# Routed rows stored twice side by side, and one store per pair of tiles, in a two-layer convolution, attention and mixture-of-experts kernel

**Profile.** The page is one execution under the profiler, slowest core; times in us unless marked ns, Lnnn a source line. Parts: engine busy times, 40 slices in busy tenths (PEclk is TensorE's granted clock), DMA queues, the critical chain, the costliest instruction groups (busy, mean ns, idle before and its releaser), DMA issues.

```text
span 1002.2 us, 10464 instructions
## 1 busy us (share of the span) xinstructions
PE 615.2 (61%) x3032; PEld 447.7 (45%) x3032; DVE 570.4 (57%) x1034; ACT 318.6 (32%) x520; POOL 466.8 (47%) x364
## 2 busy tenths in 40 slices
PE   1585868568667666554248888873776734555511
PEld 0354546446455444443136566552565633433300
DVE  3358597996775858685435656653656543323311
ACT  1425343304442615100035454552313202322300
POOL 0067789797858596898500000005667430000065
PEclk9878778658686767555569999996778856556555
DMA  6254353531645323420044554510000003343311
GB/s 254 57 132 99 94 127 84 160 103 41 156 117 126 109 71 88 99 63 0 15 163 147 172 168 144 167 49 17 14 18 19 13 9 96 90 108 85 81 34 35
DMA packets 79927, 90.75 MB, mean 91 GB/s; under 512 B 54782, under 2 KB 60158, under 8 KB 79870
## 3 DMA queue, kind: packets, MB, share of 16 engines
q1 hardware_dynamic: 75328, 84.68, 31.3%
q0 software_dynamic: 4096, 4.20, 1.8%
q10 hardware_dynamic: 446, 1.20, 0.3%
HBM read 37.67 MB, written 14.61 MB: 52 GB/s over the span
## 4 chain that ended last, share of the span: by engine, by line
issue 25%; PE 22%; POOL 21%; DVE 13%; SPq 8%; ACT 7%; DMA 4%; POOLq 0%; DVEq 0%; ACTq 0%
POOL sb_acc L1342 9%; POOL sb_yg L1373 5%; POOL xs L1354 4%; SPq L408 3%; PE ps_pa L476 2%; DVE sb_prod L1074 2%; PE ps_t L511 2%; PE ps_t L578 2%; PE ps_pb L596 2%; DVE sb_hats L1151 2%; PE ps_c L469 2%; ACT sb_hats L851 2%; PE ps_c L497 2%; POOL sb_rs L1381 1%; SPq L404 1%
## 5 line engine op out<-in xcount | busy, mean ns | idle before, releaser
L1342 POOL TENSOR_TENSOR sb_acc<-sb_acc,sb_prod 128x1024 f32<-128x1024 f32 x128 | 301.6, 2383 | 54.0 <-DVE sb_prod L1074 53.5
L1373 POOL DMA_INDIRECT sb_yg<-ys,sb_jdx x64 | 61.5, 960 | 325.1 <-DMA ys<-sb_yt 307.1
L1074 DVE TENSOR_TENSOR sb_prod<-ps_t,sb_hy 128x1024 f32<-128x1024 f32 x128 | 153.6, 1216 | 60.6 <-PE ps_t L511 37.6
L511 PE MATMUL ps_t<-sb_vbd,sb_hx 128*128 128x256 f32 x576 | 139.7, 389 | 76.1 <-DVE sb_prod L1074 68.4
L511 PEld LDWEIGHTS ps_t<-sb_vbd,sb_hx 128*128 128x128 f32 x576 | 109.5, 267 | 107.8 <-DVE sb_prod L1074 78.2
L1354 POOL DMA_INDIRECT xs<-sb_xr,sb_idx x64 | 63.9, 998 | 24.0 <-issue 15.4
L1204 DVE TENSOR_TENSOR sb_hid<-ps_t,sb_hid 114x512 f32<-114x512 f32 x69 | 46.5, 687 | 44.6 <-ACT sb_hid L872 40.9
L497 PE MATMUL ps_c<-sb_dwT,sb_omx 128*128 128x256 f32 x144 | 54.6, 537 | 22.5 <-DVE sb_hats L1060 18.9
L872 ACT ACTIVATE sb_hid<-ps_t 114x512 f32<-114x512 f32 x69 | 41.1, 598 | 46.1 <-PE ps_t L579 46.1
L497 PEld LDWEIGHTS ps_c<-sb_dwT,sb_omx 128*128 128x128 f32 x144 | 36.2, 268 | 32.0 <-issue 26.0
L476 PE MATMUL ps_pa<-sb_ypad,sb_diag 128*64 128x256 f32 x96 | 37.1, 566 | 9.9 <-ACT sb_yrep L778 9.9
(11 more groups left out here) (253 smaller groups left out, 1332.3 us busy)
## 6 DMA issues: line engine op xcount, KB each, us to landing
sb_hx<-sb_hats SPq DMA_DIRECT2D x384, 96.0 KB, 2.2
sb_acc<-in_wcat SPq DMA_DIRECT2D x16, 876.0 KB, 4.5
xs<-sb_x3t SPq DMA_DIRECT2D x16, 512.0 KB, 4.4
sb_yrep<-in_wcat SPq DMA_DIRECT2D x7, 876.0 KB, 4.5
sb_nt<-xs SPq DMA_DIRECT2D x64, 64.0 KB, 2.0
ys<-sb_yt SPq DMA_DIRECT2D x55, 64.0 KB, 2.0
sb_acc<-in_ucat SPq DMA_DIRECT2D x22, 160.0 KB, 2.3
sb_xt<-xs SPq DMA_DIRECT2D x46, 64.0 KB, 2.0
```

The costliest lines, as they stand in the source:

```text
L511: last = mm(tb[u % 2][:, j * 256:(j + 1) * 256], hx[q % 3][:, j, o:o + P], vbd[n % 2][:, j * 256:(j + 1) * 256], start=True, stop=True)
L1074: v.tensor_tensor(o.rearrange("p (g c q) -> p g c q", g=G, q=H), tb[u % 2][:, :].rearrange("p (g c q) -> p g c q", g=G, q=H), w, ALU.mult) ...
L1342: g.tensor_tensor(acc[n % 2][:, t, :], acc[n % 2][:, t, :], prod[a % 3][:, :], ALU.add).then_inc(s_pool_acc, 1)
L1373: g.indirect_dma_start(out=yg[b][:, t, z, :], out_offset=None, in_=ys[0:NJT[m] * TILE, :], in_offset=bass.IndirectOffsetOnAxis(ap=jdx[m][: ...
```

**Starting point.**

| what | us |
|---|---|
| median of 3 runs (lowest, highest) | 1004.68 (1004.22, 1006.19) |
| profiled execution: time, span | 1004.01, 1002.2 |
| convolution stage, about 0 to 498: PE, DVE, POOL busy | 309.2, 338.0, 348.9 |
| first expert stage, 498 to 678: PE, DVE, ACT busy | 136.8, 101.1, 86.4 |
| attention stage, 678 to 826: PE, DVE, POOL busy | 93.5, 79.1, 84.4 |
| second expert stage, 826 to 956: PE, DVE, ACT busy | 70.6, 44.2, 37.2 |
| last gathers and output, 956 to 1002: POOL busy | 30.3 |
| one normalised half image of the second routing (L1025, 128x64), median | 0.308 |

**Reference program.**

```python
x = x + _L0_conv_ref(_ln_c(x), ...)      # deformable 3x3 convolution, 8 groups
t = _to_tokens(x)
t = t + _L0_ffn_ref(_ln_t(t), ...)       # 8 experts, hidden 682, top 2
x = _from_tokens(t, x)
x = x + _L1_conv_ref(_ln_c(x), ...)      # linear attention, 8 heads of 32
t = _to_tokens(x)
t = t + _L1_ffn_ref(_ln_t(t), ...)       # 16 experts, hidden 128, top 2

def _L1_ffn_ref(x, gate_w, gate_b, w1, w2, w3):
    probs = jax.nn.softmax(jnp.einsum('bsd,de->bse', x, gate_w) + gate_b, axis=-1)
    top_probs, top_idx = jax.lax.top_k(probs, 2)
    top_probs = top_probs / jnp.sum(top_probs, axis=-1, keepdims=True)
    dispatch = jnp.sum(jax.nn.one_hot(top_idx, n_experts) * top_probs[..., None], axis=-2)
    hidden = _silu(jnp.einsum('bsd,edh->bseh', x, w1)) * jnp.einsum('bsd,edh->bseh', x, w2)
    expert_out = jnp.einsum('bseh,eho->bseo', hidden, w3)
    return jnp.einsum('bseo,bse->bso', expert_out, dispatch)
```

**Patch.** A row of `xs` grows from 64 to 128 floats and holds the token's 64 channels twice. The normalisation writes both copies into `xr` (the source is read twice by its access pattern), a scatter moves 512 instead of 256 bytes per row, and a tile's rows are loaded in one transfer instead of two. Zeroing `xs` takes two transfers of 512 KB per expert instead of one. The results of a unit, `yt`, are laid out as (tile, half, channel), and one transfer stores both tiles. The order strings change for all engines, in the convolution stage as well as in both routings.

```diff
-        xs = nc.dram_tensor("xs", (E1 * CAP, C), f32).ap()
+        xs = nc.dram_tensor("xs", (E1 * CAP, 2 * C), f32).ap()
-        xr = [sb(f"xr{b}", [P, TT, C]) for b in range(4)]
+        xr = [sb(f"xr{b}", [P, TT, 2 * C]) for b in range(4)]
-        xt = [sb(f"xt{b}", [P, TT, 2, C]) for b in range(LB)]
+        xt = [sb(f"xt{b}", [P, TT, 2 * C]) for b in range(LB)]
-        yt = [sb(f"yt{b}", [P, TT, 2 * C]) for b in range(2)]
+        yt = [sb(f"yt{b}", [P, 2, TT, C]) for b in range(2)]
-        nt = [sb(f"nt{b}", [P, 2, TT, 2, C]) for b in range(LB)]
+        nt = [sb(f"nt{b}", [P, 2, TT, 2 * C]) for b in range(LB)]
 # zeros(g)
-                sp.dma_start(xs[g * CAP:(g + 1) * CAP, :].rearrange("(p r) c -> p (r c)", p=P), zero[:, :]).then_inc(s_zero, 16)
+                for h in range(2):
+                    rows = xs[(2 * g + h) * CAP // 2:(2 * g + h + 1) * CAP // 2, :]
+                    sp.dma_start(rows.rearrange("(p r) c -> p (r c)", p=P), zero[:, :]).then_inc(s_zero, 16)
 # load(j)
-                for d in range(2):
-                    sp.dma_start(xt[b][:, :, d, :], rows).then_inc(s_ldx[b], 16)
+                sp.dma_start(xt[b][:, :, :], rows).then_inc(s_ldx[b], 16)
 # nload(i), for each of the two tiles a
-                    for d in range(2):
-                        sp.dma_start(nt[b][:, a, :, d, :], rows).then_inc(s_ldx[b], 16)
+                    sp.dma_start(nt[b][:, a, :, :], rows).then_inc(s_ldx[b], 16)
 # nout(i) on SyncE
-                for a in range(2):
-                    sp.dma_start(ys[(2 * i + a) * TILE:(2 * i + a + 1) * TILE, :].rearrange("(t p) c -> p t c", p=P),
-                                 yt[i % 2][:, :, a * C:(a + 1) * C]).then_inc(s_stn[i % 2], 16)
+                sp.dma_start(ys[2 * i * TILE:2 * (i + 1) * TILE, :].rearrange("(t p) c -> p t c", p=P),
+                             yt[i % 2][:, :, :, :].rearrange("p a t c -> p (a t) c")).then_inc(s_stn[i % 2], 16)
 # norm(n, j) on VectorE
-                    last = v.tensor_scalar(dst[:, t, :], src[:, t, :], mv[j][:, t, 0:1], rs[j][:, t:t + 1], ALU.subtract, ALU.mult)
+                    o, x = dst[:, t, :], src[:, t, :]
+                    if j % 2:
+                        o, x = o.rearrange("p (d c) -> p d c", d=2), V(x, [[0, 2], [1, C]])
+                    last = v.tensor_scalar(o, x, mv[j][:, t, 0:1], rs[j][:, t:t + 1], ALU.subtract, ALU.mult)
 # nout(i) on VectorE
-                v.tensor_copy(yt[b][:, :, :], cc[:, 0:2 * P].rearrange("p (t c) -> p t c", t=TT)).then_inc(s_dve_nt, 1)
+                v.tensor_copy(yt[b][:, :, :, :].rearrange("p a t c -> p t a c"), cc[:, 0:2 * P].rearrange("p (t a c) -> p t a c", t=TT, a=2)).then_inc(s_dve_nt, 1)
 # WEAVE["sp"]
-        zzzzzzzzaa aaaapaaaaz zaapzzpaaa zzpaaazzpp ppaaaaaaxx xxxdxdxdxd xdxdxdxdxd xdxdxdxdxd xdxdxdxdxd xddddxxxxx xxxddddxxx
-        xddddxxxxd dddxddddhh hhhhhh
+        zzzzzzzzaa aaaapaaaaz zpaazzpaaa zzpaaazzap pppaaaaaxx xxxdxdxdxd xdxdxdxdxd xdxdxdxdxd xdxdxdxdxd xddddxxxxx dxxddxdxxx
+        ddxxddxddx dxxdddddhh hhhhhh
```

More of the change, by code:

```diff
@@ L39 @@
     "sp": """
[L40 to L41 removed]
+        zzzzzzzzaa aaaapaaaaz zpaazzpaaa zzpaaazzap pppaaaaaxx xxxdxdxdxd xdxdxdxdxd xdxdxdxdxd xdxdxdxdxd xddddxxxxx dxxddxdxxx
+        ddxddxxddx dxxdddddhh hhhhhh
         """,
     "pe": """
[L44 removed]
@@ L45 @@
-        pttattptpt tpttttttpp ttapttapap ttaaataaaa aptatttata atttpptpat attaaapaaa aapttatpat taatttttaa taaataaaaa ttaptptapt
-        ptpaatttpt tttttaataa ataaaaatta ttpaptptat tptpttpttt tttttttttt ppttptttpp ttptttttpp ppppxxuudd uxuduudddx dududduxud
+        aaaaaaaaaa aaaaattttt atattaaata aaaattattt atttaatttt ttaaptaaap aaaaapttat ttapttptaa ptttttaatt taaataaaaa ptaptttapt
+        tattptpttp ttattatatt taaapaaaaa ptattpttat ptpatattpt ttttttatap taaapaaaaa pttatttapt tptaaptttt atatttaaap aaaaaptatt
@@ L47 @@
+        patptpattt pttttattta tatttaaapa aaaaptattp ttatptpatt tptttttttt ptpttpttpp ttptttttpp ppppxxuudd uxuduuddxd dududduxud
         udduxddudu dduxududdu xddududdux ududduxddu dudduxudud duxddududd uxududduxd dududduxud udduxddudu dduxududdu xddududdux
         ududduxddu dudduxudud duxddududd uxududdudu duddduddhe eeeehoeeoe ooorroohro eeeererhoe reoeooorro ohroeeeere rhoereoeoo
-        orroohroee eererhoere oeooorroor orrrxuxddu xdduxdduxd uxuxuddddd ddxuxduxux udddddddxu xduxuxuddd ddddxuddhh hhhhhh
+        orroohroee eererhoere oeooorroor orrrxxuxdu duddxdduxd xduuxdddud dxdxuxduud ddxduxdddx uuxddduddx dxuuddddhh hhhhhh
@@ L55 @@
-        xxduxxuxxu dddxxuxxdu xxuxxudddx xuxxduxxux xudddxxxud hhhhhhhh
+        uduuxxuudx xuuduuxxuu dxxuuxuduu dheeeeheoo oorroheeee rrheoooorr oheeeerrhe oooorrohee eerrheoooo rrorrxxxxu xxduudxxdu
+        xxdxxuuxxd dudxxxxuxx duudxxduxx dxxuuxxddu dxxxxuxudd hhhhhhhh
         """,
     "dve": """
-        aaaaaaaaat taatattttt tttaaaatat atattttaat ttatptttpt apttaaapta tatapttpaa pttatttttp tttattaaap atatapttpt atpttptptt
-        ttpttptapt aptttpttpp tataaatata tatpaatpat ptttpttapa aaptapatat ttaattattt tpattaaapt apaptatptt tptpttaatt attttttapa
@@ L60 @@
-        aatapatapt tpttpttptp attttttttt ttpttptptt ptpttptptt tttphppppp pxxxuuxxuu xxduuuduxx uudxxuuudu xxuudxxuuu duxxuudxxu
+        aaaaaaaaat taatattttt tttataaata tatattttaa ttaptttpta pttaaaptat atapttaapt ttaptttttp ttataaapta atapttptta pttptptata
+        ttttptttap ttaaaptaap tatptttptp tttaattatp tttptaptta aaptatatap ttptaaptat ttttpttapa aaptaaptat ptttptpttt aattattttp
+        tttapttaaa ptaaptatpt ttaptptttt ttptttptpt ptpttptptt tttphppppp pxxxuuxxuu xxduuuduxx uudxxuuudu xxuudxxuuu duxxuudxxu
@@ L61 @@
         uuduxxuudx xuuuduxxuu dxxuuuduxx uudxxuuudu xxuudxxuuu duxxuudxxu uuduxxuudx xuuuduxxuu dxxxuxuuud udhhheehhh eeeooerhhr
-        oorhorrorh heerheerre rooerhhroo rhorrorhhe erheerrero oerhhroorh orrorhheer heerrerooe rroororror rrrrxxxuxx duxxduxxux
-        xuxxuxxdud ddxxuxxuxx uxxdudddxx uxxuxxuxxd udddxxxdxu dhhhhhhhh
+        oorhorrorh heerheerre rooerhhroo rhorrorhhe erheerrero oerhhroorh orrorhheer heerrerooe rroororror rrrrxxxxxu xxududxxdu
+        xxxxduuxxd udxxxxuxxd uudxxdudxx xxduuxxdud xxxxxduxud dhhhhhhhh
@@ L64 @@
         """,
     "pool": """
-        ttaatttttt ttttttttta tttttttttp tttttptpta ttttttttts tttttptttp tptttttttt tapttttptt ptttsttttt satptttttp ptstttattt
-        tttttttptt ptpttttatt tttttttstt ptttptpttt tttttttttt tttptttptp ttttttttss pppshhhhhh hrhhhrrrrh hhrrrrhhhr rrrhhhrrrr
+        ttaatttttt tttttttttt atttttttpt ttttpttapt ttttttttst tttptttptp ttattttttt ttstttpttt ptpttttatt ttttttstpt ttttptptat
+        tttttttstp tttptptttt tatttttttt tstttptttp tptttttttt tttptttptp ttttttttss pppshhhhhh hrhhhrrrrh hhrrrrhhhr rrrhhhrrrr
@@ L395, in mout @@
                 sp.wait_ge(s_dve_yt, j + 1)
-                sp.dma_start(ys[j * TILE:(j + 1) * TILE, :].rearrange("(t p) c -> p t c", p=P), yt[j % 2][:, :, 0:C]).then_inc(s_sty[j % 2], 16)
+                sp.dma_start(ys[j * TILE:(j + 1) * TILE, :].rearrange("(t p) c -> p t c", p=P), yt[j % 2][:, 0, :, :]).then_inc(s_sty[j % 2], 16)
             def nload(i):
@@ L537, in xf_channels @@
                     pe.wait_ge(s_act_x1, n + 1)
-                to_channels(bank_of(n, m), xr[n % 4]).then_inc(s_pe_xf[m], 1)
+                to_channels(bank_of(n, m), xr[n % 4][:, :, 0:C]).then_inc(s_pe_xf[m], 1)
             def logits(n, m):
@@ L560, in mx_channels @@
                 b = j % LB
-                pe.wait_ge(s_ldx[b], 32 * (j // LB + 1))
+                pe.wait_ge(s_ldx[b], 16 * (j // LB + 1))
                 if j:
@@ L564, in mx_channels @@
                 for t in range(TT):
-                    last = tr(ca[:, t * P:(t + 1) * P], xt[b][:, t, :, :].rearrange("p d c -> p (d c)"), ident[:, :])
+                    last = tr(ca[:, t * P:(t + 1) * P], xt[b][:, t, :], ident[:, :])
                 last.then_inc(s_pe_mx, 1)
@@ L693, in nx_channels @@
                 b = i % LB
-                pe.wait_ge(s_ldx[b], 32 * loads(b) + 64 * (i // LB + 1))
+                pe.wait_ge(s_ldx[b], 16 * loads(b) + 32 * (i // LB + 1))
                 if i:
@@ L698, in nx_channels @@
                     for t in range(TT):
-                        last = tr(ca[:, a * TILE + t * P:a * TILE + (t + 1) * P], nt[b][:, a, t, :, :].rearrange("p d c -> p (d c)"),
+                        last = tr(ca[:, a * TILE + t * P:a * TILE + (t + 1) * P], nt[b][:, a, t, :],
                                   ident[:, :])
@@ L1210, in mout @@
                     dve.wait_ge(s_sty[b], 16 * (j // 2))
-                v.tensor_copy(yt[b][:, :, 0:C], cc[:, 0:TT * C].rearrange("p (t c) -> p t c", t=TT)).then_inc(s_dve_yt, 1)
+                v.tensor_copy(yt[b][:, 0, :, :], cc[:, 0:TT * C].rearrange("p (t c) -> p t c", t=TT)).then_inc(s_dve_yt, 1)
             def clear_rows():
@@ L1345, in scatter @@
                 if n == 0:
-                    pool.wait_ge(s_zero, 16 * (E0, E1)[m])
+                    pool.wait_ge(s_zero, 32 * (E0, E1)[m])
```

(4 more changed lines are left out.)

5 lines of the change are left out of this document (2 added, 3 removed).

**Effect.** Run time went down by 5.5%.

The kernel after takes 949.73 us (median of 4 runs, 948.81 to 950.15), the kernel before in the same job 1005.43 us (1004.22 to 1006.71). The ratio is 0.9445, with a 95% interval from 0.9428 to 0.9461: 55.7 us less, where about 22 were forecast. The profiled execution after has a span of 947.7 us.

What follows compares the result with a forecast made beforehand. The prediction took the second expert stage as bound by SyncE issuing transfers; savings of 22 to 29 us, less costs for zeroing and normalisation, gave net about 22 us less: 982 us, range 970 to 994.

Steps and rivals of the forecast that it cites:

- bound by SyncE issuing transfers: Second expert stage: SyncE's issuing, not moving or computing, sets the pace; one unit's loads start 5.54 us after the last one's.
- convolution stage's order: Convolution stage: no gain forecast; moved steps with doubled zeroing might cost 3 to 4 us per image, about 1012 us.
- row loads, one per tile: Second expert stage: two row loads fewer per unit save about 1.0 us each unit, 16 us over 16 units.
- one store per unit: Second expert stage: the merged store saves at most 0.47 us; twelve lie ahead of the last loads, so 3 to 5 us.
- order of the second expert stage: Second expert stage: stores spread between loads give back 3 to 8 us of the 10 to 14 us that three bursts wait.
- doubled zeroing, wider scatters: Start and convolution stage: eight more zeroing transfers at the start and eight later cost 0 to 3 us.
- second normalisation: Attention chain: writing twice as much costs an estimated 0.1 us more each, 1 to 2 us in all.
- TensorE's 4.4 us per unit: Second expert stage: TensorE's 70.6 us over 16 units, just under SyncE's new 5 us, so it does not stop the gain.

**Why the prediction was wrong.**

The prediction was 22 us less with a range of 970 to 994 us; measured were 55.7 us less. Its mechanism for the second expert stage, a stage bound by SyncE issuing transfers, held. It put nothing down as gain for the new order of the convolution stage, which was worth 24 us, and it under-sized the gain from the second expert stage's order.

The main cause of the measured outcome is that two stages, not one, got faster: the second expert stage by 31.6 us (127.8 to 96.2) and the convolution stage by 23.3 us (502.2 to 478.9). From the kernel before to the kernel after, each of these has one part more than the last: 1005.7, with the second expert stage's order 994.4, with the merged store 990.7, with the row loads 974.3, with the convolution stage's order 949.7 us. The steps compare medians of different jobs, whose kernels before differ by up to 1.5 us.

| term | forecast | measured | by which kernels |
|---|---|---|---|
| row loads, one per tile (with zeroing and wider rows) | 16 | 16.4; 16.9 in the old order | 990.7 to 974.3; 1006.3 to 989.4 |
| one store per unit | 3 to 5 | 3.7 with stores spread; 0.6 in bursts, inside the interval | 994.4 to 990.7; 1006.9 to 1006.3 |
| order of the second expert stage (stores spread between loads) | 3 to 8 | 11.3; 15.1 with the new layout | 1005.7 to 994.4; 989.4 to 974.3 |
| convolution stage's order | not in the sum | 24.3; 24.6 with all else new | 1005.7 to 981.4; 974.3 to 949.7 |
| doubled zeroing, wider scatters | cost 0 to 3 | cost 0 | convolution stage 478.8 us without, 478.9 with them |
| second normalisation | cost 1 to 2 | nothing clear of noise | attention stage 150.3 to 150.7 us, where kernels without it showed 150.3 to 152.2 |

**The step that failed: the convolution stage's order as a risk only.** The forecast looked at the moved letters in the convolution stage, priced the doubled zeroing there, and let the moved steps appear only as a way to lose 3 to 4 us per image. But the profile before had the loss in view: GpSimd was busy 349 of 498 us in that stage, and its stretches per image, counted in its timeline, ran from 43 to 64 us for the same 16 additions; how much of that the new letters would recover the profile does not say. The kernel before with nothing but the new order took 981.4 us and not 1005.7; the kernel after with nothing but the old one took 974.3 and not 949.7. What was lost before is shown for part of it. An image's work has a preparation (normalisation, offsets, weights), tap products (one per sampling position and half image, which VectorE weights and GpSimd adds up) and a tail (output, normalisation, routing). Between 310 and 328 us the seventh image's preparation ran as one chain over TensorE, ScalarE and VectorE with hardly a tap product between its steps, and GpSimd stood idle for 9.06 us. With the new order only from that preparation on, the kernel took 995.1 us, 12.3 less, this gap was gone, and GpSimd waited 40.4 us for VectorE's products in the stage and not 53.5 (35.6 in the kernel after). With the sixth image's preparation and the fourth's tail in the new order too, the kernel took 988.7 us.

**Lateness is not the cause by itself.** Two simpler accounts fell. Moving the fifth image's preparation alone to its new place made the kernel before slower (1035.5 us), moving it alone to its old place made the kernel after slower (967.8 us), and giving the first of these its input earlier brought 1030.6. In the last of these, VectorE waited 8.01 us for a tap product behind a block of preparation steps on TensorE, and 3.89 us for a copy that stood behind the same image's steps on ScalarE; the other two were not traced to a wait as far. By these runs the place of one image's preparation decides nothing by itself; that what pays is how preparation, tail and tap products of different images lie against each other on all engines is a reading that fits them, and no run tests it alone.

**The first half of the new order is worth nothing by itself.** With the new order only up to the fifth image's preparation the kernel took 1005.8 us against 1005.1. It gained hardly a lead: the fifth image's additions began at 265.4 us, where before had 268.0 and after 260.1, and the images behind took as long as before. With both halves the gain is 24 us and with the second alone 16.5, so the first is worth about 8 when the second follows. Which wait of the old second half holds the first one back was not isolated and stays open.

**The gain from spreading the stores was under-sized.** The forecast took the wait in three bursts (9.34 us for the first, 24.3 for all three) as 10 to 14 us and expected 3 to 8 back. The order of the stage alone gave 11.3 us, with all engines' strings changed together. Four store issues in a row took 2.0 to 2.2 us there, so the stores found their results done, and nearly the whole wait was recoverable. With the stores in bursts the merged store gave 0.6 us: half the issues, and the three bursts still took 23.3 us, so a wait for results took the place of the issues saved.

**The row loads were right.** Forecast were 1.0 us per unit, 16 in all; one unit's loads began 4.52 us after the last one's and not 5.54, and the kernels give 16.4 to 16.9 us. The forecast also named TensorE's 4.4 us per unit as just under SyncE's new pace. It was no floor: the same 288 matmuls were busy for 60.2 us after and not 70.6, at a granted clock of 0.66 and not 0.59.

**After the change SyncE still binds the stage in part.** With most weight loads issued by the idle GpSimd the kernel took 941.5 us and not 949.7; with the same loads issued by ScalarE it took 946.9, a difference close to the noise. The Trainium skill, DMA: Bandwidth & Descriptors, section Rules for kernel authors, says that spreading transfers over issuing engines brings no bandwidth and only saves the sequencer's issue time. These runs agree on the issue time: the transfers were the same, and with SyncE relieved of issuing them the stage got shorter, 96.2 to 84.8 us. They don't test the bandwidth, since the DMA engines were busy 44% of the stage before this move and 51% after it.

**What to carry to other kernels.**

Read every part of a diff as a change in its own right: letters moved in an order string at a stage "for something else" were worth 24 us here, more than the row loads that the diff was about. In a software pipeline of engines that take their steps in order, look at the time per repetition of equal work (here 43 to 64 us per image) before costing anything; uneven repetitions are a gain waiting for a better order, and a single step moved by hand can cost 18 to 29 us. An issue taken out of a queue pays only where the queue is not about to wait for a result.

**What the hardware showed that was not expected.**

Twice as many bytes written into `xs` (which brings what is written to HBM over the span from 14.61 to 25.10 MB) cost no time that can be seen: the convolution stage ended at 478.9 and 478.8 us with and without. A row load of 128 KB in rows of 512 bytes landed in 2.1 us and one of 64 KB in rows of 256 bytes in 2.0 us, so two in one cost one. The Trainium skill, DMA: Bandwidth & Descriptors, section Specifications, gives 512 bytes as the least transfer for line rate. These landings are in line with it, but at 2 us for either size they are no test of a rate.

A normalisation that writes 128 columns from 64 took 0.340 us and not 0.308, 0.03 more for twice the output, where 0.1 had been estimated.

VectorE's normalisation of a scattered half image took anything from 0.303 to 2.379 us in the convolution stage of the kernel before, for the same 128x64 elements. It was long beside a GpSimd addition (2.35 us each) and short where GpSimd was idle (one line of GpSimd's timeline, two of VectorE's):

```profile
186.61 4.64 POOL L1342 TENSOR_TENSOR sb_acc<-sb_acc,sb_prod 128x1024 f32<-128x1024 f32 x2
186.80 4.51 DVE L1025 TENSOR_SCALAR sb_xr<-sb_x1t,sb_mv,sb_rs 128x64 f32<-128x64 f32 x2
...
339.88 0.54 DVE L1025 TENSOR_SCALAR sb_xr<-sb_x1t,sb_mv,sb_rs 128x64 f32<-128x64 f32 x2
```

With the convolution stage's new order alone the 16 of them took 12.5 us in all and not 22.2. Whether that is a part of the 24 us or only comes with it was not tested.

In the second expert stage SyncE's reads of its tables cost more than its issues of transfers. The chain of waits of the kernel after, from one row load of a unit to the next:

```profile
806.04 0.38 SPq L408
...
806.46 0.27 SPq L405
...
806.77 0.15 SPq L405
...
807.02 0.27 SPq L406
...
807.32 0.15 SPq L406
...
807.73 0.38 SPq L408
```

The two issues start 1.69 us apart; 0.38 us of that is the issue, and the two table entries (L405 the expert, L406 the row) take 0.84 us without the gaps between their parts.
